# A linear-solve attention stage: order of large and small products on TensorE, and a gate product with two column groups

### Which function is being tuned?

```python
beta = hidden_states @ Wb + bb
q, k = _rope(q, k)
s = jnp.einsum('bihd,bjhd->bhij', k, k) * scale      # strict lower triangle, softmax -> p
L = p * beta.transpose(0, 2, 1)[..., None]
A = L + jnp.eye(T, dtype=L.dtype)[None, None]
u = jax.scipy.linalg.solve_triangular(A, v.transpose(0, 2, 1, 3), lower=True)
sc = jnp.einsum('bihd,bjhd->bhij', q, k) * scale     # causal, softmax -> attn
o = jnp.einsum('bhij,bhjd->bihd', attn, u).reshape(B, T, HID)
return o @ Wo
```

### What does the change do?

On TensorE the probabilities' product of the previous tile (`attend`) stands directly behind the key scores, ahead of the q projection. The y and v products of a slot are dealt out otherwise: two of v ahead of solve step 1, four of v ahead of step 2, four of y ahead of step 3, four of y ahead of the last step, and four of y and six of v behind it. The query scores are one group behind step 2 instead of two halves, and use bank B_O instead of B_V. The beta product is 8 matmuls with 32 result columns instead of 12 with 16, and VectorE adds the two column groups in one more operation. ScalarE copies the keys ahead of the exponentials, and VectorE takes beta behind a quarter of weight quantisation instead of ahead of it.

```diff
@@ scalar, a0_slot
                 take_q(g + 1)
+                take_k(g + 1)
                 exponentials(g)
-                take_k(g + 1)
                 take_v(g + 1)
@@ vector, take_rest
-                    nc.vector.tensor_tensor(beta[:, g % 2, :], ps[:, B_O, 0:NH], small_bc[:, 0, :],
+                    step(nc.vector.tensor_tensor(beta[:, g % 2, :], ps[:, B_O, 0:NH], small_bc[:, 0, :], ALU.add))
+                    nc.vector.tensor_tensor(beta[:, g % 2, :], beta[:, g % 2, :], ps[:, B_O, NH:2 * NH],
                                             ALU.add).then_inc(beta_ready, 1)
@@ vector, causal_shift
-                softmax_shift(B_V if kind(g) == "a0" else B_S, 0, cst[:, C_CAUSAL:C_STRICT], shifted)
+                softmax_shift(B_O if kind(g) == "a0" else B_S, 0, cst[:, C_CAUSAL:C_STRICT], shifted)
@@ vector, a0_slot
                 solve_step(g, 1)
+                quarter_beside_solve(g, 0)
                 take_rest(g + 1)
-                quarter_beside_solve(g, 0)
                 solve_step(g, 2)
@@ tensor, v_project
-                if is_attn(g - 1) and kind(g - 1) == "a0":
-                    pe.wait_ge(shifted, a)
@@ tensor, beta_project
-                    yield from mm3(ps[:, B_O, 0:NH], lambda k: a_hi[:, g % 2, k, :], lambda k: a_lo[:, g % 2, k, :],
-                                   lambda k: beta_w[:, 0, k, :], lambda k: beta_w[:, 1, k, :], KT, beta_mm)
+                    for k in range(KT):
+                        for part in (a_hi, a_lo):
+                            last = nc.tensor.matmul(ps[:, B_O, 0:2 * NH].rearrange("p (a n) -> p a n", a=2),
+                                                    part[:, g % 2, k, :], beta_w[:, :, k, :],
+                                                    start=(k == 0 and part is a_hi), stop=(k == KT - 1 and part is a_lo))
+                            if k == KT - 1 and part is a_lo:
+                                last.then_inc(beta_mm, 1)
+                            yield
@@ tensor, score_qk
-            def score_qk(g, half):
-
-                pe.wait_ge(v_ready, attn_index(g) + 1)
-                last = head_scores(B_V, qT, range(KT // 2 * half, KT // 2 * (half + 1)))
-                if half:
-                    last.then_inc(score_mm, 1)
+            def score_qk(g):
+
+                pe.wait_ge(o_ready, attn_index(g))
+                if not last_solve(g):
+                    pe.wait_ge(beta_ready, a0_index(g + 1) + 1)
+                head_scores(B_O, qT, range(KT)).then_inc(score_mm, 1)
@@ tensor, a0_slot
-                issue(q_project(g + 1))
                 if attends_late(g - 1):
                     attend(g - 1)
+                issue(q_project(g + 1))
...
                 solve_step(g, 0)
                 o_transpose(g - 1)
                 issue(k)
+                issue(v, 2)
                 solve_step(g, 1)
-                issue(y, 2)
                 issue(beta_project(g + 1))
-                issue(y, 1)
+                issue(v, 4)
+                if last_solve(g):
+                    issue(y, 4)
                 solve_step(g, 2)
-                issue(y, 2)
-                score_qk(g, 0)
-                issue(y, 1)
+                score_qk(g)
+                issue(y, 4)
                 solve_step(g, 3)
-                issue(y, 1)
-                score_qk(g, 1)
                 if transposed_here(g) and not last_solve(g):
                     ln_transpose(g + 2)
                 qk_transpose(g + 1)
+                issue(y, 4)
+                last_solve_step(g)
                 issue(y)
-                last_solve_step(g)
                 issue(v)
@@ tensor, gate_up
                 elif n == 2:
-                    pe.wait_ge(shifted, 2 * TILES)
+                    pe.wait_ge(v_ready, 2 * TILES)
```

### What does the profiler show before the change?

The page is one execution under the profiler, slowest core; times in us unless marked ns, Lnnn a source line. Parts: engine busy times, 40 slices in busy tenths (PEclk is TensorE's granted clock), DMA queues, the critical chain, the costliest instruction groups (busy, mean ns, idle before and its releaser), DMA issues.

```text
span 750.9 us, 34010 instructions
## 1 busy us (share of the span) xinstructions
PE 700.1 (93%) x15588; PEld 581.7 (77%) x15588; DVE 551.1 (73%) x1039; ACT 278.4 (37%) x504; POOL 104.6 (14%) x193
## 2 busy tenths in 40 slices
PE   8899998979999999997999999999999999999965
PEld 6687887768777777775889998987877888877854
DVE  6798857867888877876495363559998787777764
ACT  4533334433534434344483342535434121221121
POOL 3211121120110210200001010101103011111121
PEclk9899999999999999999899999999999999999986
DMA  8333100010101001010130030102320000000001
GB/s 293 117 118 82 44 7 3 7 59 4 60 4 59 5 3 60 9 56 4 58 119 24 1 127 1 57 5 71 113 67 3 4 3 2 3 17 17 17 30 42
DMA packets 16654, 33.32 MB, mean 44 GB/s; under 512 B 2048, under 2 KB 2176, under 8 KB 16512
## 3 DMA queue, kind: packets, MB, share of 16 engines
q1 hardware_dynamic: 15856, 29.95, 11.8%
q0 software_dynamic: 512, 1.05, 0.7%
q10 hardware_dynamic: 144, 0.15, 0.1%
HBM read 29.05 MB, written 2.10 MB: 41 GB/s over the span
## 4 chain that ended last, share of the span: by engine, by line
PE 79%; DVE 9%; issue 6%; ACT 2%; POOL 1%; DMA 1%; SPq 0%; ACTq 0%; DVEq 0%; POOLq 0%
PE ps L1162 14%; PE ps L1166 12%; PE ps L1164 12%; PE ps L1521 11%; PE ps L1304 8%; PE ps L1392 7%; PE ps L1535 6%; PE ps L1196 3%; PE ps L1325 2%; PE ps L1294 2%; PE ps L1366 2%; PE ps L1335 1%; DVE stats L792 1%; DMA xres<-x 1%; DVE row_max L813 1%
## 5 line engine op out<-in xcount | busy, mean ns | idle before, releaser
L1162 PE MATMUL ps<-wt,a_hi 128*128 128x512 f32 x252 | 105.8, 420 | 0.8 <-issue 0.7
L1166 PE MATMUL ps<-wt,a_lo 128*128 128x512 f32 x252 | 101.1, 401 | 0.0
L1164 PE MATMUL ps<-wt,a_hi 128*128 128x512 f32 x252 | 100.3, 398 | 0.5 <-issue 0.5
L459 POOL TENSOR_SCALAR norm<-mean_var 128x1 f32<-128x1 f32 x48 | 11.9, 247 | 563.7 <-DVE mean_var L793 563.1
L1392 PEld LDWEIGHTS ps<-solve 32*32 32x32 f32 (+2 forms) x5120 | 65.8, 105 | 30.2 <-issue 21.8
L1392 PE MATMUL ps<-solve 32*32 32x64 f32 (+3 forms) x5120 | 74.0, 208 | 14.8 <-issue 9.1
L1521 PE MATMUL ps<-a_hi,wt 128*128 128x256 f32 x320 | 79.8, 290 | 1.5 <-issue 1.2
L1521 PE MATMUL ps<-a_lo,wt 128*128 128x256 f32 x320 | 79.1, 284 | 0.0
L550 ACT ACTIVATE ex<-sc 128x512 f32<-128x512 f32 x32 | 20.2, 631 | 147.0 <-DVE sc L814 147.0
L1521 PEld LDWEIGHTS ps<-a_hi,wt 128*128 128x128 f32 x320 | 61.5, 192 | 2.0 <-issue 1.3
L1521 PEld LDWEIGHTS ps<-a_lo,wt 128*128 128x128 f32 x320 | 61.8, 193 | 0.2
(11 more groups left out here) (136 smaller groups left out, 1459.8 us busy)
## 6 DMA issues: line engine op xcount, KB each, us to landing
raw<-gate_w SPq DMA_DIRECT2D x3, 1024.0 KB, 5.3
raw<-up_w SPq DMA_DIRECT2D x3, 1024.0 KB, 5.7
raw<-down_w SPq DMA_DIRECT2D x3, 1024.0 KB, 5.4
raw<-a_wqkv SPq DMA_DIRECT2D x3, 1024.0 KB, 5.3
raw<-x_wo SPq DMA_DIRECT2D x2, 1024.0 KB, 6.1
raw<-a_wo SPq DMA_DIRECT2D x2, 1024.0 KB, 5.2
out<-xres SPq DMA_DIRECT2D x8, 256.0 KB, 2.0
xres<-x SPq DMA_DIRECT2D x1, 1280.0 KB, 9.9
```

Of the source, the lines that this page charges most:

```text
L1162: nc.tensor.matmul(dst, hi(k), w_hi_of(k), start=(k == 0), stop=False)
L1164: nc.tensor.matmul(dst, hi(k), w_lo_of(k), start=False, stop=False)
L1166: last = nc.tensor.matmul(dst, lo(k), w_hi_of(k), start=False, stop=(k == nk - 1))
```

### How long did it take before?

| what | value |
|---|---|
| time, median of 3 (lowest to highest) | 749.96 us (749.69 to 754.6) |
| profiled execution: its time, its span | 752.65 us, 750.9 us |
| TensorE matmul (PE) busy | 700.1 us, 93% |
| VectorE (DVE) busy | 551.1 us, 73% |
| ScalarE (ACT) busy | 278.4 us, 37% |
| GpSimd (POOL) busy | 104.6 us, 14% |
| solve products, L1392 | 5120, from 119.5 to 354.2 us, 208 ns mean |

### Faster or slower?

The kernel now needs 0.69% more time.

| | before | after |
|---|---|---|
| time, median of 11 runs (lowest to highest) | 750.98 us (748.54 to 754.74) | 757.95 us (750.7 to 762.06) |
| profiled execution: its time, its span | 752.65 us, 750.9 us | 758.55 us, 756.7 us |
| TensorE matmul busy | 700.1 us | 696.9 us |
| mean granted clock of TensorE | 0.974 | 0.963 |

The ratio after to before is 1.0069, 95% interval 1.0038 to 1.0100: slower by 0.7%. It is taken over undisturbed runs alone, so it is less than the quotient of the two medians.

What follows compares the result with a forecast made beforehand. TensorE was taken to bound the stage; 1.6 us a slot saved, less 0.2 and another 0.2, left 1.2, over eight slots 9.6, less a little: 9 us, so 741 us, 735 to 747 in 8 cases of 10.

Steps and rivals of the forecast that it cites:

- the first one of the prediction: Solve stage: TensorE bounds it, busy 28.1 of a 29.4 us slot, with one large idle ahead of solve step 1.
- Fewer beta products: Beta product in each slot: 4 of 12 products go, 0.11 us apart, 32 columns costing the same as 16; saves 0.44 us.
- Fewer interruptions: TensorE's slot: runs of large products fall from ten to six; four interruptions fewer at 0.17 us save 0.68 us.
- two v products in the idle ahead of step 1: Ahead of solve step 1: 0.92 us is empty; two v products fill it with 0.47 us moved from behind the last step.
- Probabilities' product directly behind the key scores: After the key scores in each slot: part of the regrouping into fewer runs of large products, each interruption costing 0.17 us.
- Ahead of the stage the change does nothing: Before the solve stage: no term; the sum takes 1.2 us over eight slots, less a little for first and last.
- the way to 758 us: Slot end: exponentials, transpose and quantisation quarter end 3 us later, losing 1 us net a slot; no separate chance given.
- key scores that follow the last step 1.4 us sooner: Slot end: VectorE had only 2.1 us to spare, exponentials stand behind 2.37 us of key copies; 0.2 us taken off.

### Why was the prediction wrong?

The forecast was 741 us, a gain of 9; the kernel became slower by 0.7% (756 us by the ratio). The main cause is that TensorE runs out of instructions: its program comes in blocks of 256 instructions that never started less than 3.2 us apart, small groups use one up in 1.2 to 2 us, and idle at block boundaries rose from 21.9 to 33.2 us with the change. In the seven slots that the comparison covers (key scores to key scores) it rose from 10.6 to 19.2 us, and time at 1.2 GHz (granted clock 0.50), where large products start 0.43 us apart instead of 0.23, from 6.8 to 13.7 us: 8.6 and about 3.4 us lost against a gain of about 10, so that the slots became 2 us longer. The kernel before with 750 instructions added on TensorE and no work took 768.4 us against 750.1, which shows that the instruction stream is what this stage is short of; 32 instructions put in front of the changed kernel moved the stops by 32 instructions.

The step that failed is the first one of the prediction, that TensorE's products bound the stage and that its one large idle is the wait for the chain over VectorE, GpSimd and ScalarE ahead of solve step 1. Idle in which TensorE has no instruction had no term in the sum, nor had the clock. In the seven slots before there were already 10.6 us of that idle and 6.8 us at half clock, and both grew as said. The page of the kernel before had shown this kind of idle, 9.1 us of "issue" in front of solve products, which I passed over.

These two account for every kernel that was run, by one trace of each. With boundary stops and half the time at 1.2 GHz taken off, the seven slots take 200.9 us in the kernel before, 200.2 with the stage's weight loads cut in it and 200.3 with the 750 instructions added. In the changed kernel they take 190.8 us, 190.5 with the loads cut and 190.2 shifted by 32 instructions; with the probabilities' product put back they take 191.9, and with that and the loads cut 193.2. So the new order is worth about 10 us in seven slots, 1.4 a slot, and in the slots it is the stops and the clock that take it away.

Point by point:

- *Fewer beta products save 0.44 us a slot, with 32 columns at the price of 16.* Right: the new ones start 0.11 us apart, as the old ones did.
- *Fewer interruptions and two v products in the idle ahead of step 1; 1.2 us a slot in all.* The mechanism held, and the size was near. The work went: in the seven slots TensorE's busy time fell by 4.3 us although more of it ran at 1.2 GHz, and a slot at full clock with its stops taken off went from 28.76 to 27.33 us. The idle for ScalarE's copies fell from 4.9 to 2.7 us. With the probabilities' product put back and the stage's weight loads cut, the seven slots are 5.3 us shorter than those of the kernel before with the same loads cut, 0.76 us a slot, with 14.9 us of boundary stops in the stage against 11.5. One term was counted high: runs of large products that a small group ends fall from nine to six, since the y products on both sides of the beta product run on without a loss (0.23 and 0.11 us between starts), so three interruptions go and not four.
- *Probabilities' product directly behind the key scores: taken as a gain, one interruption less (0.17 us).* This was the dearest part. With it the last solve step, the key scores and this product stand with ten large products between them: 298 products, close to 600 instructions or more than two blocks, in some 6 us. Its groups broke for 1.0 to 1.7 us in three slots. With this part alone undone the kernel took 752.1 us, which can't be told from before (ratio 0.9996, 0.9955 to 1.0037; 0.3% more by the medians).
- *Ahead of the stage the change does nothing.* Not said, but in the sum: I counted slots only. The beta product before the first slot has 8 instructions less; behind it the probabilities' product of the last x tile stopped for 2.24 us at a boundary (at 107 us), where the kernel before ran through, and the stage began 2.76 us later. The same stop, of 2.24 to 2.51 us, is there with the probabilities' product put back, with the loads cut and with both, and not with the kernel shifted by 32 instructions. That one has another of 2.8 us elsewhere in the x stage, so a shift alone gains nothing that can be relied on.
- *The exponentials behind the key copies: the way to 758 us.* The measured time is near 758, but not by this way: that is chance. VectorE did wait 1.57 us for the exponentials and began the softmax of the key scores 0.8 us behind them, where this way asked for about 2.2 us; waits of TensorE for ScalarE fell from 4.9 to 2.7 us. The price was worked out from key scores that follow the last step 1.4 us sooner, and that was misread. Behind the last step ten large products stand in place of twelve. From the start of the last step to the key scores it is 3.77 us (235.01 to 238.78) against 4.98 in the kernel before (230.91 to 235.89), and some 0.7 us of the difference is a boundary stop there, so the new order brings them 0.5 us sooner.

A stop can cost more than its length. In the seven slots of the changed kernel the granted clock was 0.50 for 3.4 us, with large products 0.43 us apart, behind the stops at 168.1, 205.0, 242.6 and 324.5 us (1.57 to 2.43 us long); behind those at 155.2 and 292.2 us (1.99 and 2.57 us) it stayed at 1.00. With the added instructions this second price was the larger one, 12.6 of 21.4 us.

What stays open: how much of the 11.3 us is due to closer groups and how much to where the boundaries happen to fall. The return of the probabilities' product took 6 us of it away in the stage, the rest isn't divided. What decides whether the clock falls behind a stop isn't shown either. Nor was the beta product tried alone.

### What carries over to other kernels?

Where one engine issues hundreds of small instructions, look for idle that no engine releases, inside groups of equal instructions; number the instructions, and if the stops keep a fixed distance modulo 256, it is the instruction stream. Then count instructions as well as work: keep no more than one block's worth of small products in any 3.4 us (an estimate from the least distances between packets here, 3.2 to 3.4 us), put large ones between groups rather than save the gap between them, and keep large loads away from dense stretches. And since any change of a few instructions moves every boundary behind it, stops appear and vanish far from the edit; try a shift before a difference of 0.5% is put down to an idea.

### What did the runs show of the hardware?

- Two instruction blocks of TensorE started 3.2 us apart at the least, in all eight traces (3.21 to 3.39 us): about 1 us from the crossing of a boundary to the start of the packet, 0.9 to 1.6 us for 16 KB, and at least 1.2 us from landing to the first product.
- After a crossing TensorE has one more block of 256 instructions in hand: where the next came late, it stopped exactly 256 instructions on. The Trainium skill ("Runtime: NRT & Kernel Launch", section "Instruction fetch mechanics") gives TensorE's store as 2048 instructions; the runs show no more than two blocks at work, crossed and next.
- An instruction packet waits behind a load of 1 MB: 4.0 us from crossing to start at 198.6 us and at 286.0 us in the kernel after, each time until the load ends.
- Some blocks start late with no load near: 5.7 us after the crossing at 99.1 us in the kernel after, 4.7 us at 213.2 us, and three of 4.0 to 5.0 us in the solve slots with the loads cut. What holds them wasn't found.
